# Graph stage: where a broadcast row is loaded, and the order of the last gather's products

## What was changed

The load of `dinv_row` is issued by SyncE behind the five batches of `y`, where ScalarE issued it on a queue of its own at the start of the stage. In the fourth gather the strips 22, 23 and 24 are taken together after strip 21, bank by bank: three products into a bank, then the next bank. A new semaphore counts finished banks, and VectorE waits for one bank before each of its eight multiplications, where it waited for all 100 strips.

```diff
-    RING = STRIPS
+    RING, LAST = STRIPS, 3
...
             @block.sync
                 for m in range(T // FEW):
                     now = slice(m * FEW, (m + 1) * FEW)
                     move(sp, y[:, now, :], g.results.rearrange("(t p) d -> p t d", p=P)[:, now, :], y_in[m])
+                sp.dma_start(dinv_row[:], g.dinv[None, :].to_broadcast([128, N])).then_inc(row_in, 16)
...
             @block.scalar
-                act.dma_start(dinv_row[:], g.dinv[None, :].to_broadcast([128, N])).then_inc(row_in, 16)
...
             @block.tensor
+                def product(o, s, c, f):
+                    i, chunks = ORDER[o]
+                    t0, k = chunks[c]
+                    lo = (t0 - chunks[0][0]) * P
+                    return nc.tensor.matmul(bank[2 * c + f][:, 0:k * P], (msg if i == 0 else later)[:, s, f * 128:(f + 1) * 128],
+                                            strips[:, nth(o, s) % RING, lo:lo + k * P], start=(s == 0), stop=(s == T - 1))
...
+                        if o == 3 and s >= T - LAST:
+                            continue
                         for f in range(F):
                             for c, (t0, k) in enumerate(chunks):
-                                lo = (t0 - chunks[0][0]) * P
-                                mm = nc.tensor.matmul(bank[2 * c + f][:, 0:k * P], rows[:, s, f * 128:(f + 1) * 128],
-                                                      strips[:, n % RING, lo:lo + k * P], start=(s == 0), stop=(s == T - 1))
+                                mm = product(o, s, c, f)
                         mm.then_inc(strip_used, 1)
...
+                for c in range(4):
+                    for f in range(F):
+                        for s in range(T - LAST, T):
+                            mm = product(3, s, c, f)
+                        mm.then_inc(bank_done, 1)
...
             @block.vector
-                dve.wait_ge(strip_used, 4 * T)
                 for n in range(F * 4 + 1):
                     if n < F * 4:
                         c, f = n // F, n % F
+                        dve.wait_ge(bank_done, n + 1)
                         V.tensor_tensor(outT[:, f, whole(c)], bank[2 * c + f][:, 0:wide(c)], dinv_row[:, whole(c)],
                                         ALU.mult).then_inc(out_ready, 1)
```

More of the change, by code:

```diff
@@ L2015, in second_gnn @@
         strip_in, w_in = g.strip_in, g.gnn_in
-        looped, strip_used = sem("looped"), sem("strip_used")
+        looped, strip_used, bank_done = sem("looped"), sem("strip_used"), sem("bank_done")
         agg_dve, agg_act, upped = sem("agg_dve"), sem("agg_act"), sem("upped")
@@ L2124, in down @@
                         mm.then_inc(downed, 1)
+                def product(o, s, c, f):
[4 more added lines that the diff above has]
+                                            strips[:, nth(o, s) % RING, lo:lo + k * P], start=(s == 0), stop=(s == T - 1))
                 loops = 0
                 for o, (i, chunks) in enumerate(ORDER):
-                    rows = msg if i == 0 else later
                     between = {}
```

## What the kernel has to compute

```python
def gcn_conv(x, src, dst, w, W, b, n):
    xw = x @ W
    deg = jax.ops.segment_sum(w, dst, num_segments=n)
    dinv = jnp.where(deg > 0, jax.lax.rsqrt(deg), 0.0)
    norm = dinv[src] * w * dinv[dst]
    out = jax.ops.segment_sum(xw[src] * norm[:, None], dst, num_segments=n)
    return out + b
...
x = x + _L0_ffn_ref(_layernorm(x, axis=-1)[None], ...)[0]
# second graph network, on identity = _layernorm(x)
out = jax.nn.relu(gcn_conv(identity, src, dst, w, W1, b1, n))
out = gcn_conv(out, src, dst, w, W2, b2, n)
mean, var = out.mean(axis=0), out.var(axis=0)
out = (out - mean) * jax.lax.rsqrt(var + BN_EPS) * gamma + beta
x = x + jax.nn.relu(out + identity)
```

## Baseline

| | us |
|---|---|
| median of three runs | 2051.06 |
| the profiled execution's own time | 2045.7 |
| its span | 2044.0 |
| TensorE matmul busy over the span (84%) | 1721.7 |
| VectorE busy over the span (47%) | 950.8 |
| products of the third and fourth gather (x700) | 264.1 |
| VectorE waits for the fourth gather's products | 163.7 |
| TensorE waits for ScalarE after it | 14.1 |

### Its profile

One profiled execution on the slowest core, in us unless ns is written; L12 is line 12 of the kernel. 1 busy time (PEld: TensorE's weight loads), 2 busy tenths in 40 slices (PEclk: granted clock), 3 DMA queues, 4 the chain that ended last, 5 costly groups with the idle time before them and its releaser, 6 DMA issues. The chain is left out here.

```text
span 2044.0 us, 31143 instructions
## 1 busy us (share of the span) xinstructions
PE 1721.7 (84%) x10397; PEld 1192.1 (58%) x10397; DVE 950.8 (47%) x2156; ACT 514.5 (25%) x1213; POOL 347.2 (17%) x440
## 2 busy tenths in 40 slices
PE   3879999957898857999869999999999743999990
PEld 2669999957898624666624445555444322656660
DVE  8988999967674553445550001010100284333334
ACT  3437888861110021221120000000000020222220
POOL 0003333310000003332100000000000000455550
PEclk7999999988999777999979999999999866999995
DMA  4113444440005052334255533344655061122217
GB/s 82 38 57 117 140 141 139 138 128 2 33 33 130 1 166 67 111 117 126 69 154 156 146 108 110 108 113 133 183 143 155 20 202 61 48 57 59 58 47 188
DMA packets 118944, 208.84 MB, mean 102 GB/s; under 512 B 31799, under 2 KB 94924, under 8 KB 118453
## 3 DMA queue, kind: packets, MB, share of 16 engines
q1 hardware_dynamic: 90251, 178.46, 30.9%
q0 software_dynamic: 25056, 23.92, 4.3%
q10 hardware_dynamic: 3524, 5.00, 0.7%
HBM read 141.46 MB, written 68.19 MB: 103 GB/s over the span
## 5 line engine op out<-in xcount | busy, mean ns | idle before, releaser
L2157 PE MATMUL bank_w<-strips_w,room_w 125*128 125x500 f32 (+1 forms) x700 | 267.0, 543 | 29.2 <-DVE room_w L2204 27.2
L2157 PE MATMUL bank_w<-strips_w,later_w 125*128 125x500 f32 (+1 forms) x700 | 264.1, 538 | 3.2 <-DVE aggT_w L2211 1.6
L2157 PEld LDWEIGHTS bank_w<-strips_w,room_w 125*128 125x128 f32 x700 | 127.4, 192 | 171.1 <-issue 143.0
L2157 PEld LDWEIGHTS bank_w<-strips_w,later_w 125*128 125x128 f32 x700 | 126.0, 190 | 141.6 <-issue 139.7
L826 DVE TENSOR_TENSOR hot_b<-hot_b,marks 125x1512 bf16<-125x1512 bf16 (+1 forms) x175 | 150.9, 862 | 23.1 <-DVE hot_b L819 0.3
L920 PE MATMUL p_cw<-hot_b 125*125 125x252 bf16 x625 | 151.4, 278 | 5.7 <-ACT h L875 0.7
L855 POOL COPY degs_now<-marks 125x16 bf16 (+3 forms) x175 | 93.2, 533 | 337.9 <-PE p_cw L923 188.2
L923 PE MATMUL p_cw<-hot_b 125*125 125x126 bf16 x1250 | 150.3, 220 | 0.0
L923 PEld LDWEIGHTS p_cw<-hot_b 125*125 125x125 bf16 x1250 | 145.1, 138 | 0.0
L1907 PE MATMUL p_out_f<-w_first,hid_f 128*125 128x256 f32 x512 | 112.6, 381 | 0.8 <-ACT hid_f L1924 0.8
L2646 ACT ACTIVATE hidT_v<-p_h_v,b_v 128x125 f32<-128x125 f32 x232 | 65.5, 366 | 187.0 <-PE p_h_v L2605 186.9
(11 more groups left out here) (433 smaller groups left out, 2697.6 us busy)
## 6 DMA issues: line engine op xcount, KB each, us to landing
strips_w<-weights_dram SPq DMA_DIRECT2D x50, 875.0 KB
strips_w<-weights_dram SPq DMA_DIRECT2D x50, 492.2 KB
weights_dram<-h SPq DMA_DIRECT2D x100, 218.8 KB
w_first<-in_L_ffn_w_dram SPq DMA_DIRECT2D x16, 1024.0 KB
weights_dram<-h SPq DMA_DIRECT2D x75, 164.1 KB
w_all<-in_L_ffn_W_dram SPq DMA_DIRECT2D x16, 512.0 KB
y_u<-results_dram SPq DMA_DIRECT2D x10, 560.0 KB
strips_w<-weights_dram SPq DMA_DIRECT2D x50, 101.6 KB
```

Source lines behind the costliest of these rows:

```text
L2157: mm = nc.tensor.matmul(bank[2 * c + f][:, 0:k * P], rows[:, s, f * 128:(f + 1) * 128], strips[:, n % RING, lo:lo + k * P], start=(s == 0) ...
```

## Expected

The prediction took the kernel as bound by a serial chain through a 577 us stretch where TensorE never runs dry. Savings of 4.1 + 7.6 = 11.7 us off 2051.06 gave 2039.4 us, between 2035.5 and 2044.5.

## Measured

The kernel now needs 0.51% less time.

| | before | after |
|---|---|---|
| median of six runs, us | 2052.37 | 2041.30 |
| lowest and highest, us | 2049.08, 2054.26 | 2039.70, 2044.12 |
| the profiled execution's own time, us | 2045.70 | 2039.96 |
| its span, us | 2044.0 | 2038.3 |

The ratio of the times, after to before, is 0.9949 with a 95% interval of 0.9937 to 0.9962. That is 10.5 us less, between 7.8 and 12.9.

What follows compares the result with a forecast made beforehand.

Steps and rivals of the forecast that it cites:

- The start: At the graph stage's start, with the degrees' row queued behind, the first batch is there near 1031.5, 4.1 us earlier.
- The end: At the fourth gather's end, VectorE keeps pace bank by bank, so the eighth scaling starts 7.6 us earlier.
- TensorE issues a product every 0.42 us: In the fourth gather, 46 products in 19.45 us; the last 24 then finish one bank every 1.27 us.
- Everything up to the last strip moves by this: Between the stage's two ends, later batches outpace VectorE, so all work before the last strip comes 4.1 us earlier.
- The way to the other side: Shorter idle stretches shift TensorE's clock; a later stage loses 15 us, ending near 2054; chance of slower 0.02.
- The other risk: In the last 24 products, three in a row into one bank take 0.6 us each, costing 4.3 us more.

## Review

### Why the prediction was nearly right

The forecast was 2039.4 us, 11.7 us off; the kernel took 2041.3 us against 2052.37, by the ratio 10.5 us off (7.8 to 12.9). The main cause of the gain is that two serial pieces of the graph stage, one at each end of some 577 us in which TensorE is the bound, became shorter: from the stage's first issue to the first product 11.89 us instead of 16.32, and from the last product to the batch norm's aggregate 1.92 us instead of 9.50.

**The start: right, 4.1 us forecast, 4.43 found.** The forecast said that the degrees' row, 1.60 MB on the other queue, held up a first batch of only 0.64 MB. Its own terms, a start at 1028, 2.7 us of transfer and 0.5 us for landing, give 1031.2 and not the 1031.5 that it used, so 4.4 us; the 0.5 us was taken from no row, and what was measured is the whole wait for the batch, 5.09 us. With this load alone moved behind the batches, the first batch came 5.20 us after the first issue instead of 9.51, and the kernel took 2047.94 us against 2052.04 (ratio 0.9974, 0.9963 to 0.9985). With the row left on ScalarE's own queue and issued 34 us into the stage the batch came after 5.20 us too, so what counted was that both were in flight at once. How the row held up the batch shows in the kernel before: from 1028.5 to 1032 us the row's queue moved 100 packets of 12.5 KB and the batches' queue 99 of 1 KB, that is 1.25 MB against 0.10 MB. The Trainium skill, DMA: Bandwidth & Descriptors, section "Queues, rings and completion order", says that each of the transfer engines takes turns between the queues that have work for it; the traces agree, with these 100 packets beside 99.

**The end: right in size, wrong in its pace.** The forecast had VectorE scale the first seven banks while TensorE fills the rest, and saved 7.6 us; 7.58 were found, and with the order of the products alone changed the kernel took 2045.31 us against 2052.04 (ratio 0.9968, 0.9954 to 0.9982). But the step "TensorE issues a product every 0.42 us" failed: 0.42 us is one record of the trace, and an fp32 product of the program is two. A bank so became whole every 2.52 us, not every 1.27. That the sum came out is luck: both paces are slower than the 1.17 us that VectorE needs for a bank, so either gives 7.6 us. With only the last strip taken apart the mistake shows: by 0.42 us a product the aggregate comes 6.6 us after the last product, and 3.88 us were measured.

**"Everything up to the last strip moves by this": the step that failed.** The first product came 4.43 us earlier in the stage, but the stretch from it to the last product grew from 576.67 to 578.82 us. No wait in it grew; TensorE's granted clock was at 1.2 GHz for 6.20 us from the first product on, where it had been for 5.24, and after a pause of 1.99 us between the first two gathers it fell to 1.2 GHz again for 3.4 us. That is 0.48 + 1.7 = 2.2 us. In the eight traces of the kernels before and after and of their variants the stretch is 574.05 us plus half of the time at the lower clock at its start, plus 1.7 us where the clock fell after the pause, to within 0.03 us. With ten unread products added to the kernel after, issued while TensorE waited for its first messages, the clock was up when they came, the stretch was 574.07 us, and the kernel took 2035.82 us against 2050.47 (ratio 0.9921, 0.9901 to 0.9941). The forecast of 11.7 us off so missed by 1.8 us in this stage, since the start gave 0.3 us more than forecast and the clock took 2.15 us back: the two profiled executions differ by 9.86 us there, and the kernels by 10.5 us by the measured times, whose interval of 7.8 to 12.9 holds 9.86 and 11.7 alike.

**The way to the other side.** A lower clock after shorter idle stretches was named, but placed in a later stage and priced at 15 us. It came in the same stage and took 2.15 us. The other risk, slower products when three in a row go to one bank, did not show: 576.52 us with three strips taken apart, 576.49 with one.

**What stays open.** Whether the earlier start itself makes the clock rise later is not settled. With the earlier start and no added products it was low for 6.20, 5.96, 6.20 and 2.96 us, and fell after the pause in the first three of these; with the later start for 5.24, 4.96 and 4.88, and never fell. Four traces beside three are too few to tell a rule from chance. Nor is it settled what makes the clock fall after a pause of the same 1.99 us in some executions only. How long it was low at the start and whether it fell may have one cause, since in all three falls it fell 167.3 us after it had risen.

### What to carry to other kernels

At the seam of a long bound stretch, ask what is in flight beside the one small transfer that the first instruction waits for, and issue whatever is wanted only much later behind it. Where a reduction fills several banks in turn, let its last rounds go bank by bank and signal each: the consumer's whole queue but the last item disappears, as soon as a bank takes the producer longer than the consumer; reckon that pace from the consumer's rows after a trial, or from products of the program, not from records of the trace. And if TensorE idles ahead of such a stretch, a handful of unread products there can be worth more than they cost; here they ended 1.31 us before the first product that counted, and no run tells what a longer gap does.

### What the runs showed of the hardware

- The time that the clock is low from the first product on was 2.96 to 6.20 us in seven traces whose programs issue the same products there. The Trainium skill, TensorE: Matmul & The Clock Gate, section "What's actually happening", says that the gate's counting does not start with the kernel, so that the rise depends on where the first product lands; the traces agree in so far as two executions of the kernel after differ (6.20 and 5.96 us), but no run here shows where a first product landed.
- The clock fell after a pause of only 1.99 us, in three of eight traces, all of them with 5.96 us or more at the low clock at the start; it did not fall in the five with 5.24 us or less. The fall came 0.35 to 0.47 us after the products were on again and 167.3 us after the rise; the clock was low for 3.4 us, which cost 1.7 us.
- An fp32 product with 500 columns takes 0.84 us at the full clock, in two records of 0.42 us.
- Two queues in flight at once moved about as many packets each and not as many bytes: in 3.5 us 100 of 12.5 KB and 99 of 1 KB in the kernel before (1.25 and 0.10 MB), and 99 and 116 in the kernel with the banks' order alone.
- A batch of 0.64 MB lands 5.1 to 5.3 us after the issue when it is alone, and 9.5 to 10.0 us after it with a row of 1.60 MB on the other queue.
